# Attention: three score banks, and the output's transposes and projection moved into the shared work bank

## What was changed

A third score bank is made out of the one that `out_ps` had. `out_ps` becomes a view of `work_ps`, so the output's two transposes, the transpose back and the projection take turns with everything else that uses that bank. They move to other items, the first projection part moves from item 10 to 11 (and VectorE's part of it from 11 to 12), and waits are added by which each user of the bank follows the reader of the one before.

```diff
-    AT_MAX, AT_PROJECT, AT_OUT0, AT_OUT1, AT_BACK, AT_Y = (1, 23), (10, 13, 16, 19), 27, 7, 11, 15
+    AT_MAX, AT_PROJECT, AT_OUT0, AT_OUT1, AT_BACK, AT_Y = (1, 23), (11, 13, 16, 19), 25, 4, 7, 9
...
-        score_ps = [ps(f"score{i}", [P, SEQ]) for i in range(2)]
+        score_ps = [ps(f"score{i}", [P, SEQ]) for i in range(3)]
...
-        out_ps = ps("out", [P, CH, D])
+        out_ps = work_ps[:, :].rearrange("p (c d) -> p c d", c=CH)
... project, part 0
-                    at_least(pe, route.logits_copied, b - 3)
+                    at_least(pe, x_done, b - 2)
... turn_max
                 if group:
                     pe.wait_ge(m_lo_done, 2 * b + 1)
                     at_least(pe, route.logits_copied, b - 1)
+                    at_least(pe, o_rows_done, 2 * b - 1)
                 else:
                     pe.wait_ge(v_rows_done, projected)
+                    at_least(pe, x_done, b - 1)
... score
-                at_least(pe, exp_done, b * ITEMS + i - 1)
-                pe.matmul(score_ps[i % 2][:, :], stacked_head(k_stack, q, h)[:, c * P:(c + 1) * P],
+                n = b * ITEMS + i
+                at_least(pe, exp_done, n - 2)
+                pe.matmul(score_ps[n % 3][:, :], stacked_head(k_stack, q, h)[:, c * P:(c + 1) * P],
... turn_out
                 if group:
-                    pe.wait_ge(o_rows_done, 2 * b + 1)
+                    pe.wait_ge(m_lo_done, min(2 * b + 4, 2 * SEQS))
+                    pe.wait_ge(route.logits_copied, min(b, SEQS))
                 else:
+                    pe.wait_ge(m_lo_done, min(2 * b + 3, 2 * SEQS))
+                    pe.wait_ge(v_rows_done, min(b + 3, SEQS))
                     at_least(pe, x_done, b)
+                    g = chosen_in(b)
+                    if g is not None:
+                        pe.wait_ge(route.ranked, (g + 1) * Route.RANK_STEPS)
... turn_rows
+                pe.wait_ge(o_rows_done, min(2 * b + 3, 2 * SEQS))
... ranks
-                pe.wait_ge(route.logits_copied, b - 1)
+                pe.wait_ge(x_done, min(b, SEQS))
... exponential
-                act.activation(probs[i % (2 * BURST)][:, :], score_ps[i % 2][:, :], ACT.Exp, scale=HEAD ** -0.5)\
+                act.activation(probs[i % (2 * BURST)][:, :], score_ps[n % 3][:, :], ACT.Exp, scale=HEAD ** -0.5)\
```

## The computation

```python
x = x + attn_a(layernorm(x))      # 8 heads of 16, softmax over 512 keys
x = x + ffn(layernorm(x))         # 8 experts, the best 2 of each token
x = x + attn_b(layernorm(x))      # 64 heads of 2, running sums
x = x + ffn(layernorm(x))         # the same experts

def attn_a(y):                    # x is 16 sequences x 512 tokens x 128, float32
    Q, K, V = y @ Wq + bq, y @ Wk + bk, y @ Wv + bv      # split into 8 heads of 16
    attn = softmax(Q @ K.T * 16 ** -0.5)                 # per head, 512 x 512
    return (attn @ V) @ Wo + bo
```

## Where the time went without the edit

| | before |
|---|---|
| time, median of 3 runs | 1550.46 us (1548.01 to 1558.87) |
| the profiled execution: its own time, its span | 1535.96 us, 1534.2 us |
| busy TensorE, VectorE, ScalarE, GpSimd | 1268.3, 887.9, 717.8, 717.2 us |
| VectorE's maxima (L1002) x512 | 339.8 us busy, 97.7 us idle before them, most of it for the matmul L759 |
| ScalarE's exponentials (L917) x512 | 296.1 us busy, 123.5 us idle before them, for the matmul L782 |
| idle of the weight load of the scores (L782) | 172.1 us, most of it for ScalarE's L917 |

### One profiled run, no edit

How to read it: one execution, slowest core, us unless ns; L and a number is a source line. 1 busy time by engine, 2 the same in 40 slices (tenths; PEclk the granted TensorE clock), 3 DMA queues, 4 the chain that set the end, 5 groups by cost and what they waited for, 6 DMA issues and landing times. The chain is left out here.

```text
span 1534.2 us, 23493 instructions
## 1 busy us (share of the span) xinstructions
PE 1268.3 (83%) x6516; PEld 778.6 (51%) x6516; DVE 887.9 (58%) x2538; ACT 717.8 (47%) x1575; POOL 717.2 (47%) x912
## 2 busy tenths in 40 slices
PE   1899988989899898729999976999999329999960
PEld 1434434434444343317777753666666217777740
DVE  2778878888878777333333325788886603333322
ACT  2267767767666666513333323455454113333310
POOL 3211151524343532335666652256666646666654
PEclk9999999999998999859999996999999559999985
DMA  5334363323232321036666633112101136666648
GB/s 154 52 57 106 56 133 53 73 47 69 54 61 58 72 56 39 15 97 176 186 189 185 186 107 114 42 47 63 45 32 39 43 113 187 187 184 186 186 140 271
DMA packets 106322, 159.57 MB, mean 104 GB/s; under 512 B 23557, under 2 KB 54938, under 8 KB 106192
## 3 DMA queue, kind: packets, MB, share of 16 engines
q1 hardware_dynamic: 88912, 123.93, 32.5%
q0 software_dynamic: 17280, 34.13, 6.8%
HBM read 91.05 MB, written 47.26 MB: 90 GB/s over the span
## 5 line engine op out<-in xcount | busy, mean ns | idle before, releaser
L1002 DVE TENSOR_REDUCE a_neg_max<-a_max 128x1 f32<-128x512 f32 x512 | 339.8, 681 | 97.7 <-PE a_max L759 94.7
L1366 POOL DMA_INDIRECT token_rows<-f_y_rows,f_rows x284 | 279.0, 983 | 204.0 <-DVE f_y_rows L1344 150.2
L917 ACT ACTIVATE a_probs<-a_score 128x512 f32<-128x512 f32 x512 | 296.1, 597 | 123.5 <-PE a_score L782 122.1
L782 PE MATMUL a_score<-q_stack,k_stack 64*128 64x512 f32 x512 | 228.7, 496 | 21.5 <-ACT a_probs L917 20.9
L759 PE MATMUL a_max<-k_stack,q_stack 64*128 64x512 f32 x512 | 233.7, 512 | 5.0 <-DMA k_stack<-a_k_lo 4.1
L1344 DVE TENSOR_TENSOR f_y_rows<-f_y,f_rows 128x256 f32<-128x256 f32 x142 | 60.3, 425 | 294.1 <-PE f_y L1286 294.1
L1303 ACT COPY f_x_turned<-f_turned 128x256 f32<-128x256 f32 x142 | 52.9, 372 | 271.4 <-PE f_turned L1260 271.3
L782 PEld LDWEIGHTS a_score<-q_stack,k_stack 64*128 64x128 f32 x512 | 90.7, 197 | 172.1 <-ACT a_probs L917 132.8
L794 PE MATMUL a_pv<-a_probs,a_v_ones 128*32 128x512 f32 x1024 | 154.8, 676 | 0.3
L563 POOL DMA_INDIRECT sorted_rows<-a_r_rows,a_r_places x128 | 124.0, 969 | 63.4 <-issue 35.2
L1270 PE MATMUL f_main<-f_x_turned,f_weights 128*128 128x256 f32 x568 | 149.6, 387 | 0.0
(11 more groups left out here) (309 smaller groups left out, 2132.2 us busy)
## 6 DMA issues: line engine op xcount, KB each, us to landing
f_weights<-packs SPq DMA_DIRECT2D x142, 312.0 KB, 2.9
f_rows<-sorted_rows SPq DMA_DIRECT2D x142, 132.0 KB, 2.9
q_stack<-a_q_hi SPq DMA_DIRECT2D x64, 128.0 KB
k_stack<-a_k_hi SPq DMA_DIRECT2D x64, 128.0 KB
b_pair<-token_rows SPq DMA_DIRECT2D x32, 256.0 KB, 2.9
f_pair<-token_rows SPq DMA_DIRECT2D x32, 256.0 KB, 4.1
token_rows<-f_y_rows,f_rows POOLq DMA_INDIRECT x284, 2.8
x_all<-in_x SPq DMA_DIRECT2D x16, 256.0 KB, 5.3
```

The source lines that it names most:

```text
L782: pe.matmul(score_ps[i % 2][:, :], stacked_head(k_stack, q, h)[:, c * P:(c + 1) * P], stacked_head(q_stack, q, h), start=True, stop=True). ...
L917: act.activation(probs[i % (2 * BURST)][:, :], score_ps[i % 2][:, :], ACT.Exp, scale=HEAD ** -0.5)\
L1002: dve.tensor_reduce(neg_max[:, h, c:c + 1], max_ps[j % 3][:, :], AX.X, ALU.max, negate=True)\
L1366: pool.indirect_dma_start(out=dispatch.token_rows[:, :], out_offset=bass.IndirectOffsetOnAxis(ap=rows[n][:, c, AT_ID:AT_ID + 1].bitcast(U3 ...
```

## Measured

New time over old: 1.0744, so slower.

| | before | after |
|---|---|---|
| time, median | 1549.24 us (1545.64 to 1558.87) | 1663.8 us (1663.37 to 1673.51) |
| ratio to before, 95% interval | | 1.0744 (1.0681 to 1.0807) |
| profiled execution: its time, its span | 1535.96, 1534.2 us | 1663.43, 1661.7 us |

What follows compares the result with a forecast made beforehand. The prediction took the exchange between TensorE, ScalarE and VectorE, no full engine, to set the attention layer's pace. About 30 us won less 12 us of hand-overs made 18 us net: 1532 us, between 1505 and 1560.

Steps and rivals of the forecast that it cites:

- The gain of the third bank: Attention layer: one more item of lead for TensorE wins a third of VectorE's idle of about 95 us, about 30 us.
- The price of the hand-overs: TensorE's waits around the projection and next projection's first part: about 0.8 us of VectorE's idle per sequence, 12 us in 16.
- The shared bank: Output steps sharing the work bank: closer projections make TensorE wait for VectorE and ScalarE, costing 12 us of the gain.
- The rival: Five new hand-overs each starve VectorE for 0.68 us: 54 us against 30 won, 1574 us; slower by over 1%: 0.19.

## Looking back

### Why the prediction was wrong

**Main cause.** The change moves the second of the output's two transposes and its projection close behind the copies of ScalarE and VectorE that they read (`pv_sb` and `o_lo`). TensorE works through its list in order and stands there, while scores and maxima wait behind it. With the output's four steps moved alone, every bank where it was, the kernel took 1616.9 us beside 1547.3 (ratio 1.048, interval 1.0395 to 1.0565), and TensorE's wait for `o_lo` grew from 0.6 to 19.3 us. Per turn, the 32 exponentials of one sequence, that is 39.2 us instead of 35.9 at the same clock of 0.93.

That is about half of the loss (3.3 of 8.1 us per turn, 4.8 of 7.4% of the time). The turns, in one trace each, show how the loss builds up: 35.9 us before, 40.0 with the whole new order, 41.5 with the bank shared as well, 44.0 with the third score bank, whose step comes with a fall of the clock from 0.90 to 0.81. The ratios of the times go the same way: 1.0385, 1.0539, 1.0744.

**The gain of the third bank, foreseen at 30 us: none.** The prediction took VectorE's waiting for maxima (79.9 us in 520) as what could be won, and a third of it as the bank's share. The score's wait for exponentials did shrink, from 117.3 to 30.0 us. But TensorE only reached the next small work sooner, and VectorE's wait grew to 133.2 us. With scores and maxima multiplied twice, so that the clock was 0.98 in both, two banks and three ran 375 and 376 exponentials in 500 us. At the clock as it falls by itself, two banks took 1632.1 us and three 1663.8. Only in the first turn, where there is hardly any output yet, does the bank seem to gain: 32 exponentials in some 33 us instead of 35, both at a clock of 0.95. (With two banks and only the output's steps moved it was as quick, 32 in 33 us, but at a clock of 1.00.) Before, and after:

```profile
67.00:102.00 35.00, 17.80 (x32) 0.95 0.28 48
```
```profile
68.00:101.00 33.00, 17.38 (x32) 0.95 0.30 51
```

The Trainium skill, on the page "Perfetto Trace Analysis", section "Optimizing Tensor Performance", advises to rotate independent matmul groups through different PSUM banks, so that emptying one overlaps the next group. At an equal clock the first turn agrees (33 against 35 us, one trace each). In the later turns one bank more won nothing, as TensorE stood at the small work instead.

**The price of the hand-overs, foreseen at 12 us: 53 us for the new order alone, 70 us in the run with only the output's steps moved.** Some of this, 18 us in the trace of the latter, is a last turn at a clock of 0.50; the turns before it grew by 3.3 us, and by 4.1 with the whole new order, where 0.8 had been allowed. The prediction named the right place, the projection two items behind the transpose back, and counted `o_lo`, `o_hi` and a maximum. It then let filled banks cover more than half of these 1.94 us. What it left out is what follows the wait: 1.5 us of projection, then the start of a score before ScalarE has anything to do. In the trace one such place left ScalarE idle for 1.92 us and VectorE for 1.51 us. It also passed over the second of the output's two transposes, which now stands one item behind the copy of `pv` (18.5 us of waiting after the change, none listed before).

**The shared bank**, which the prediction blamed for these waits, is the smaller part: order and sharing together took 1632.1 us, the order alone 1610.2, both beside 1557.4, with intervals that overlap (1.0425 to 1.0654, and 1.0274 to 1.0497). What sharing adds by itself shows ahead of the next projection's transposes of normed rows, which must wait until the output has been added into x: 5.0 us of idle weight load with the order alone, 20.8 with the bank shared.

**The clock was not in the sum.** Between 100 and 600 us it fell from 0.93 to 0.81. Between the levels of 2.4 and 1.2 GHz this is 14% of the time at the lower one before ((1 - 0.93) * 2) and 38% after. With doubled matmuls and a clock of 0.98 the changed kernel's turn was 42.6 us instead of 44.0, although it did more. At that clock the kernel before, doubled as well, needed 39.1 us. So 3.5 us per turn, of the 8.1 us in all, remain at an even clock and are waits; how the rest divides between waits that the doubling filled and the clock can't be told from these runs. Beside these turns, the last one took 44 us at a clock of 0.57 after and 30 us at 1.00 before, 14 of the 127.5 us between the two traces. The Trainium skill, on the page "TensorE: Matmul & The Clock Gate", section "A second HAM failure mode: psum-queue depth-cycling", tells of a kernel that cycles through PSUM banks and idles so often between its groups of matmuls that the clock swings between its levels. The 0.81 here, and 0.98 once there was more to multiply, agree with it.

**The rival** (1574 us, VectorE starved at each new hand-over) had the right side and the right kind of mechanism. It fell short of the 1663.8 us because it still credited the bank with 30 us, counted one maximum, 0.68 us, for each place, and left the clock out too.

**Open:** why three banks let the clock fall further than two (0.81 against 0.90) was not tried by itself, nor the third bank with the old distances, for which PSUM has no ninth bank. Why the last turn fell to half clock is open as well.

### What to carry to other kernels

Look-ahead on one stream was worth nothing here while other steps in the same in-order list waited for short chains over two engines. For each such step, add up the copies that it waits for, its own work and the start of the next stream matmul, and keep that many items between producer and consumer. Here four items between transpose back and projection were all but free (0.6 us of waiting for `o_lo` from 80 to 600 us), and two were not (19.3 us). An engine's idle time can't be counted as winnable without looking at which waits it hides.

### What the runs showed of the hardware

Doubling all scores and maxima on TensorE cost the changed kernel nothing: ratio 1.0759 against 1.0744, with the clock at 0.98 instead of 0.81. In the kernel before, whose clock had little to win (0.93), the same doubling cost 4.2%. Of the 80 us between those two traces, 26 lie in the last turn, which ran at a clock of 0.54 there (56 us against 30).

The last turn, in which TensorE has scores but no maxima to compute, is short or long with the clock. In the kernel before, and in the changed one:

```profile
605.00:635.00 30.00, 18.49 (x33) 1.00 0.07 24
```
```profile
716.00:760.00 44.00, 18.18 (x34) 0.57 0.05 16
```

That is 14 us of the 127.5 us between the two traces. The clock fell in the kernel before with doubled matmuls (0.54) and not in the changed kernel with doubled matmuls (1.00). In the traces of the other four kernels it fell too, to between 0.50 and 0.61, and the turn took 44 to 55 us; what decides it stays open.
